# The conditioning products of a block: from two-pass float32 to three passes of split operands

## The chip, the cores and the metric

The kernel runs on one core of one Trainium2 chip. The metric is device time of one launch in microseconds; a lower time is better.

## The reference, cut to what matters

One transformer-like block over x (8 batches x 128 tokens x 256 features, float32). It begins with a conditioning layer: a dense product plus a low-rank adapter chosen per batch, scaled. Its result h0 feeds a scan mixer, then come attention over a paged cache and a feed-forward layer with ternary weights.

```python
def cond(x, W, A, Bm, scalings, adapter_idx):
    H = einsum('btd,od->bto', x, W)
    xa = einsum('btd,brd->btr', x, A[adapter_idx])
    delta = einsum('btr,bor->bto', xa, Bm[adapter_idx])
    return H + delta * scalings[adapter_idx][:, None, None]
x = x + attn(cond(x, ...))        # 32 heads, states decayed by exp(-exp(a_log))
x = x + ffn(cond2(x, ...))
```

## The kernel before, in words

**Layout.** Tokens lie along the free axis, 1024 columns in two halves of 512 (HALF). Features are split in two blocks of 128 partitions (KD = 2). The weights come transposed from the host: aT (adapters), wcT (dense), bT (adapter out), wa (decay rates), and per head group g of 8 the mixer's weights wbc and wxz.

**The front.** All engines' programs are written out by hand, each in its own order, and meet at semaphores. SP issues the loads in order (lines 373 to 389): aT, two blocks of the first half of xT, wcT, the second half of xT, bT, the adapter indices adi, the scalings scal, the table con (729.5 KB: identity, eye, masks and a few narrow columns), kvl, wa, wbc, wxz, gam, woutT, dcol. PE, for each half, multiplies aT by x (L1408), wcT by x (L1414, four products of 512 columns in float32, which the trace shows as eight matmul instructions), waits for the masked adapter activations xam, and adds bT times xam (L1419). DVE makes the mask amask (L879) from adi, scal and one column of con, and with it xam from PSUM (L893, function adapted). ACT copies the finished h0 to h0hi (L634, type fp32r, a rounded float32) and DVE subtracts to get h0lo (L903, low_part). PE then forms the decay logits from wa in three passes, high by high, high by low, low by high (L1426 to L1428), for each half after `pe.wait_ge(s_h0lo, half * 2 + 2)`.

**Between the two low_part pairs** DVE has the first five steps of beta_rows (L911, L915), a running sum over the 16 row blocks of woutT that is used only at the kernel's end; the other eleven come after the decay is written. DVE's address steps (L931 to L956) lie between, with taddr (L937), on which POOL's indirect loads of the tables wait (L446).

**Weights of group 0.** POOL splits wbc and wxz into high and low parts (L436, L438) as soon as each has landed; for later groups ACT and DVE do it (high_bc, high_xz, low_bc, low_xz).

**The decay.** ACT takes exp twice per half (L637, L640) into decT, DVE zeroes one column (L958), SP writes decT to DRAM and reads it back broadcast over partitions (L392, L395), and DVE scans each pair of batches (L966, with eye from con).

**The mixer.** PE projects eight tiles (states, L1442 to L1445, three passes), ACT evicts each one (evict, L648) out of two alternating PSUM banks; then per pair p: products (L1462), gates, inputs and, one pair later, mix (L1501 transposes, L1510), which waits for DVE's products gT (L992). A loop runs this over the eight groups. ACT has a throw-away Silu (L712) ahead of the first eviction, at which the table for Silu is loaded. Projection to the output, attention and the feed-forward layer follow from about 300 us.

Of the kernel before, what the change touches and what calls it, by code (L numbers as in the profile page):

```python
# [16 lines left out]
F32 = mybir.dt.float32  # L17
# [4 lines left out]
ALU = mybir.AluOpType  # L22
ACT = mybir.ActivationFunctionType
AX = mybir.AxisListType

P = 128
B, T, DM = 8, 128, 256
TOK = B * T
HALF = TOK // 2
KD = DM // P  # L30
# [5 lines left out]
FT = DI // P  # L36
# [59 lines left out]
def build(nc, d, out):  # L96
    ctx = ExitStack()
    with ctx:
# [6 lines left out]
        def sems(names):  # L105
            return [sem("s_" + name) for name in names.split()]
# [60 lines left out]

        s_front, s_front2, s_con, s_mid, s_late = sems("front front2 con mid late")
        s_wc, s_xT1, s_bT, s_wain, s_drow = sems("wc xT1 bT wain drow")
# [5 lines left out]
        s_zero, s_ones, s_qall = sems("zero ones qall")  # L175

        s_xa, s_xam, s_h0, s_h0hi, s_h0lo, s_wa = sems("xa xam h0 h0hi h0lo wa")

# [74 lines left out]
        ea = y_flat[0:H, 4352:5376].rearrange("p (b t) -> p b t", b=B)  # L253
        decT = y_flat[0:H, 5376:6400].rearrange("p (b t) -> p b t", b=B)
        g6, g7 = (y_flat[:, g * 2048:(g + 1) * 2048] for g in (6, 7))
        inside, below = (g6[:, n * 576:(n + 1) * 576].rearrange("p (b n) -> p b n", b=B) for n in range(2))
# [114 lines left out]
        def _(sp):  # L371
# [8 lines left out]
            sp.dma_start(scal[:], d["scal"]).then_inc(s_front2, 16)  # L380
            sp.dma_start(con[:], d["con"]).then_inc(s_con, 16)
            sp.dma_start(kvl[:], d["kv_len"].partition_broadcast(P)).then_inc(s_late, 16)
# [45 lines left out]
        def _(pool):  # L428
# [5 lines left out]
            for raw, hi, lo, landed, done in ((wbc, wbc_hi, wbc_lo, s_wbc_in, s_wbc), (wxz, wxz_hi, wxz_lo, s_wxz_in, s_wxz)):  # L434
                pool.wait_ge(landed, 16)
                nc.gpsimd.tensor_tensor(hi[:], raw[:], zero[:].unsqueeze(2).broadcast_to([P, KD, 512]), ALU.add).then_inc(s_hi, 1)  # L436
                pool.wait_ge(s_hi, 1 if raw is wbc else 2)
                nc.gpsimd.tensor_tensor(lo[:], raw[:], hi[:].bitcast(F32), ALU.subtract).then_inc(done, 1)  # L438
# [190 lines left out]
        def _(act):  # L629

            for u in range(4):
                m, half = u % 2, u // 2
                act.wait_ge(s_h0, u + 1)
                nc.scalar.copy(h0hi[:, m, half * HALF:(half + 1) * HALF], bank[:, 2 + u, :]).then_inc(s_h0hi, 1)  # L634
# [76 lines left out]
            act.wait_ge(s_ones, 1)  # L711
            nc.scalar.activation(std[:, 0:1], ones[:, 0:1], ACT.Silu)  # L712
            for u in range(8):
                evict(0, 0, u)
            with act.Fori(0, NG - 1) as g:
                group(g, True)
# [151 lines left out]
        def _(dve):  # L868
            step = Count()
            dve.wait_ge(s_front2, 32)  # L870
            nc.vector.tensor_copy(adf[:], adi[:]).then_inc(s_dve, 1)
            step.next()
            nc.vector.memset(ones[:], 1.0).then_inc(s_ones, 1)
            nc.vector.memset(magic[:, 0:1], MAGIC).then_inc(s_ones, 1)
            nc.vector.memset(magic[:, 1:2], -MAGIC).then_inc(s_ones, 1)
            nc.vector.memset(magic[:, 2:3], -HALF_MAGIC).then_inc(s_ones, 1)
            dve.wait_ge(s_con, 16)
            dve.wait_ge(s_dve, step.now())
# [38 lines left out]

            adapted(0)
            dve.wait_ge(s_wain, 16)
            nc.vector.tensor_copy(wa_hi[:], wa).then_inc(s_dve, 1)  # L920
# [5 lines left out]
            low_part(1)  # L926
            beta_rows(0, 5)
            low_part(2)
# [29 lines left out]
            nc.vector.memset(decT[:, :, 0:1], 0.0).then_inc(s_dec0, 1)  # L958
            beta_rows(5, FT)

# [80 lines left out]
            def rows_written(p):  # L1041
                if p == 1:
# [7 lines left out]
                    nc.vector.scalar_tensor_tensor(wini[:], win[:], -1.0, wz[:], ALU.add, ALU.add).then_inc(s_win, 1)  # L1050

            scans(0, 0, 0, 3)
            dve.wait_ge(s_drow, 16)
# [345 lines left out]
        def _(pe):  # L1399
            pe.sem_inc(s_proj, 16)  # L1400
            pe.sem_inc(s_y, 2)
            for half in range(2):
                hs = slice(half * HALF, (half + 1) * HALF)
                pe.wait_ge(s_xT1, 16) if half else pe.wait_ge(s_front, 16)
                for k in range(KD):
                    if half == 0:
                        pe.wait_ge(s_xT0[k], 16)
                    last = nc.tensor.matmul(bank[:, half, :], aT[:, k, :], xT[:, k, hs],  # L1408
                                            start=k == 0, stop=k == KD - 1)
                last.then_inc(s_xa, 1)  # L1410
                pe.wait_ge(s_wc, 16)
                for m in range(2):
                    for k in range(KD):
                        nc.tensor.matmul(bank[:, 2 + 2 * half + m, :], wcT[:, k, m * P:(m + 1) * P], xT[:, k, hs],  # L1414
                                         start=k == 0, stop=False)
                pe.wait_ge(s_bT, 16)
                pe.wait_ge(s_xam, half + 1)
                for m in range(2):
                    nc.tensor.matmul(bank[:, 2 + 2 * half + m, :], bT[:, m * P:(m + 1) * P], xam[:, hs],  # L1419
                                     start=False, stop=True).then_inc(s_h0, 1)  # L1420
# [435 lines left out]
```

## Time and profile before

| what | us |
|---|---|
| median of 3 runs (lowest to highest) | 483.49 (482.39 to 483.91) |
| the profiled execution's own time | 482.45 |
| its span in the trace | 480.6 |
| PE matmul busy in the span | 442.9 (92%) |
| DVE busy | 347.1 (72%) |
| ACT busy | 240.1 (50%) |
| POOL busy | 133.6 (28%) |

The span is what the trace covers; the profiled execution's own time is 1.85 us longer. Matmuls are pipelined and their ends are modelled, so the distance from one start to the next tells more than the duration shown. A row's bracket names the idle time just ahead of the instruction and what ended it; PEld is PE's loading of the stationary operand, which runs beside the matmuls.

### The profile page before, as it was taken

The page shows a single profiled execution, that of the slowest core. Times are in us where ns is not written, and L with a number is a line of the kernel's source. Part 1 is how long each engine was busy: PE and PEld are TensorE (multiplying, and loading weights), DVE is VectorE, ACT ScalarE, POOL GpSimd, SP SyncE. Part 2 cuts the span into 40 slices and gives each one's busy share as a digit, 9 for nine tenths or more (in the row PEclk, how much of TensorE's full clock was granted, in tenths as well). Part 3 has the DMA queues.
Part 4 walks back from the last instruction along what each step waited for, and adds up shares of the span by engine and source line. Part 5 has one row for each costly group of instructions (what it writes and reads, how often), then busy time and mean ns, then how long its engine had stood idle before and what let it go on. Part 6 is the DMA issues. An engine that isn't in the chain of part 4 may idle for free.

```text
span 480.6 us, 9563 instructions
## 1 busy us (share of the span) xinstructions
PE 442.9 (92%) x3475; PEld 363.6 (76%) x3482; DVE 347.1 (72%) x719; ACT 240.1 (50%) x447; POOL 133.6 (28%) x146
## 2 busy tenths in 40 slices
PE   6889999999999999999999999999999298888874
PEld 2468979879889889889789788888898265565552
DVE  0777784994985877967958947845556667899866
ACT  1253553454454444534535535323154268999972
POOL 1764721422401503303303100335421475000000
PEclk9999999999999999999999999999999759999999
DMA  7547344243323423432322200811100111000000
GB/s 249 222 74 235 105 132 87 55 120 87 78 97 87 131 67 64 131 87 82 104 98 66 44 1 1 302 51 55 45 11 24 38 34 53 2 12 24 13 13 33
DMA packets 26906, 38.63 MB, mean 80 GB/s; under 512 B 2869, under 2 KB 22841, under 8 KB 26496
## 3 DMA queue, kind: packets, MB, share of 16 engines
q1 hardware_dynamic: 25472, 35.98, 25.1%
q0 software_dynamic: 1408, 2.33, 1.9%
q8 instruction: 14, 0.23, 0.2%
q14 instruction: 12, 0.10, 0.1%
HBM read 36.96 MB, written 2.23 MB: 82 GB/s over the span
## 4 chain that ended last, share of the span: by engine, by line
PE 77%; ACT 10%; DVE 4%; DMA 3%; issue 3%; SPq 1%; POOL 0%; POOLq 0%; DVEq 0%; ACTq 0%
PE bank L1543 12%; PE bank L1462 7%; PE bank L1442 7%; PE bank L1510 7%; PE bank L1444 6%; PE bank L1445 6%; PE bank L1477 4%; PE bank L1491 3%; PE bank L1490 3%; PE bank L1489 3%; PE bank L1478 3%; PE bank L1479 3%; PE bank L1501 3%; ACT nwt L816 3%; PE bank L1686 3%
## 5 line engine op out<-in xcount | busy, mean ns | idle before, releaser
L966 DVE TENSOR_TENSOR_SCAN dec<-dec,con 128x1024 f32<-128x1024 f32 x32 | 76.1, 2379 | 2.7 <-DMA dec<-dec_scratch 2.7
L648 ACT COPY bcT<-bank 128x512 f32<-128x512 f32 x64 | 37.5, 588 | 49.5 <-PE bank L1445 49.5
L1543 PE MATMUL bank<-woutT,y_T 128*128 128x257 f32 x256 | 58.0, 380 | 0.0
L992 DVE TENSOR_TENSOR gT<-bank,dec 128x512 f32<-128x512 f32 x64 | 40.8, 680 | 21.1 <-PE bank L1462 20.9
L685 ACT ACTIVATE sz<-bank 128x512 f32<-128x512 f32 x32 | 19.1, 598 | 73.8 <-PE bank L1479 70.4
L1442 PE MATMUL bank<-h0hi,wbc_hi 128*128 128x512 f32 x128 | 52.5, 410 | 0.6 <-ACT bcT L648 0.6
L1543 PEld LDWEIGHTS bank<-woutT,y_T 128*128 128x128 f32 x256 | 47.8, 190 | 6.4
L1444 PE MATMUL bank<-h0lo,wbc_hi 128*128 128x512 f32 x128 | 50.2, 392 | 0.0
L1445 PE MATMUL bank<-h0hi,wbc_lo 128*128 128x512 f32 x128 | 49.9, 390 | 0.0
L1004 DVE TENSOR_TENSOR ysum<-bank,xd 128x512 f32<-128x512 f32 x32 | 22.1, 690 | 34.0 <-PE bank L1510 24.0
L549 POOL TENSOR_SCALAR woutT<-woutT,gam 128x256 f32<-128x256 f32 x16 | 14.8, 924 | 103.8 <-PE bank L1510 103.8
L1477 PE MATMUL bank<-h0hi,wxz_hi 128*128 128x256 f32 x128 | 39.4, 308 | 0.0
L1462 PE MATMUL bank<-bcT 64*128 64x128 f32 x512 | 37.2, 285 | 0.0
L1489 PE MATMUL bank<-wxz_hi,h0hi 128*128 128x256 f32 x128 | 36.2, 283 | 0.0
L1490 PE MATMUL bank<-wxz_lo,h0hi 128*128 128x256 f32 x128 | 36.2, 283 | 0.0
L1491 PE MATMUL bank<-wxz_hi,h0lo 128*128 128x256 f32 x128 | 36.2, 283 | 0.0
L1479 PE MATMUL bank<-h0hi,wxz_lo 128*128 128x256 f32 x128 | 36.1, 282 | 0.0
L1478 PE MATMUL bank<-h0lo,wxz_hi 128*128 128x256 f32 x128 | 36.1, 282 | 0.0
L1462 PEld LDWEIGHTS bank<-bcT 64*128 64x128 f32 x512 | 31.1, 187 | 6.6 <-issue 5.6
L1510 PE MATMUL bank<-gT,x_sb 128*64 128x128 f32 x512 | 35.0, 279 | 0.1
L1442 PEld LDWEIGHTS bank<-h0hi,wbc_hi 128*128 128x128 f32 x128 | 24.0, 187 | 10.2 <-ACT bcT L648 3.3
L1510 PEld LDWEIGHTS bank<-gT,x_sb 128*64 128x64 f32 x512 | 27.3, 136 | 5.5 <-issue 5.2
(250 smaller groups left out, 1000.2 us busy)
## 6 DMA issues: line engine op xcount, KB each, us to landing
dec<-dec_scratch SPq DMA_DIRECT2D x32, 512.0 KB, 5.2
wbc<-in_wbc SPq DMA_DIRECT2D x8, 512.0 KB, 6.1
wxz<-in_wxz SPq DMA_DIRECT2D x8, 512.0 KB, 3.5
woutT<-in_woutT SPq DMA_DIRECT2D x1, 2080.0 KB, 11.3
nwt<-in_w SPq DMA_DIRECT2D x2, 1024.0 KB, 8.7
x<-in_x SPq DMA_DIRECT2D x2, 512.0 KB, 4.7
newkv_scratch<-kvrow SPq DMA_DIRECT2D x8, 128.0 KB, 1.7
out_x<-y_T SPq DMA_DIRECT2D x8, 128.0 KB, 1.7
```

What stands on the lines that cost most here:

```text
L966: nc.vector.tensor_tensor_scan(of, of, eye, 0.0, ALU.mult, ALU.add).then_inc(s_scan, 1)
L1442: nc.tensor.matmul(bank[:, u % 2, :], wbc_hi[:, k, ms], h0hi[:, k, sl], start=k == 0, stop=False)
L1444: nc.tensor.matmul(bank[:, u % 2, :], wbc_hi[:, k, ms], h0lo[:, k, sl], start=False, stop=False)
L1445: last = nc.tensor.matmul(bank[:, u % 2, :], wbc_lo[:, k, ms], h0hi[:, k, sl], start=False, stop=k == KD - 1)
L1462: last = nc.tensor.matmul(bank[:, 2 + 2 * s + e, b * PT + i * T:b * PT + (i + 1) * T], bcT[rows, i, ts], bcT[rows, 2 + i, ts], start=True, ...
L1477: nc.tensor.matmul(to, wxz_hi[:, k, zs], h0hi[:, k, pair], start=k == 0, stop=False)
L1478: nc.tensor.matmul(to, wxz_hi[:, k, zs], h0lo[:, k, pair], start=False, stop=False)
L1489: nc.tensor.matmul(to, h0hi[:, k, ts], wxz_hi[:, k, 0:GW], start=k == 0, stop=False)
L1490: nc.tensor.matmul(to, h0hi[:, k, ts], wxz_lo[:, k, 0:GW], start=False, stop=False)
L1491: last = nc.tensor.matmul(to, h0lo[:, k, ts], wxz_hi[:, k, 0:GW], start=False, stop=k == KD - 1)
L1510: last = nc.tensor.matmul(bank[e * HP:(e + 1) * HP, 6, i * PT + b * T:i * PT + (b + 1) * T], x_sb[:, s, b * GW + h * HP:b * GW + (h + 1) * ...
L1543: last = nc.tensor.matmul(bank[:, 4 + n % 2, 0:DM + 1], y_T[:, c, n * T:(n + 1) * T], woutT[:, c, 0:DM + 1], start=c == 0, stop=c == FT - 1)
```

## The change

The dense products wcT by x are done like the later ones, in three passes over high and low parts, for which ACT rounds x and wcT and DVE subtracts. The parts have no buffers of their own: x's lie in wbc_hi, wbc_lo, wxz_hi and wxz_lo (first half in wbc's, second in wxz's), wcT's in the second half of h0lo. POOL's split of group 0's weights therefore waits for the finished products of a half. The table con is loaded in two parts, its narrow columns (51 of 1459) first, and only the scans wait for the rest. DVE makes its constants first. All 16 steps of beta_rows come after the decay is handed on. ACT's throw-away Silu comes after the first eviction. The products with aT and bT stay in float32.

```diff
--- before.py
+++ after.py
@@ -165,7 +165,7 @@
 
 
 
-        s_front, s_front2, s_con, s_mid, s_late = sems("front front2 con mid late")
+        s_front, s_front2, s_col, s_con, s_mid, s_late = sems("front front2 col con mid late")
         s_wc, s_xT1, s_bT, s_wain, s_drow = sems("wc xT1 bT wain drow")
         s_xT0 = [sem(f"s_xT0_{k}") for k in range(KD)]
         s_wbc_in, s_wxz_in = sems("wbc_in wxz_in")
@@ -174,6 +174,7 @@
 
         s_zero, s_ones, s_qall = sems("zero ones qall")
 
+        s_xh, s_xl, s_wch, s_wcl = sems("xh xl wch wcl")
         s_xa, s_xam, s_h0, s_h0hi, s_h0lo, s_wa = sems("xa xam h0 h0hi h0lo wa")
 
         s_alog, s_dec, s_dec0, s_decd = sems("alog dec dec0 decd")
@@ -252,6 +253,8 @@
         wa = y_flat[:, 4096:4352].rearrange("p (k n) -> p k n", k=KD)
         ea = y_flat[0:H, 4352:5376].rearrange("p (b t) -> p b t", b=B)
         decT = y_flat[0:H, 5376:6400].rearrange("p (b t) -> p b t", b=B)
+        xT_hi, xT_lo = (wbc_hi, wxz_hi), (wbc_lo, wxz_lo)
+        wcT_hi, wcT_lo = h0lo[:, :, HALF:HALF + DM], h0lo[:, :, HALF + DM:TOK]
         g6, g7 = (y_flat[:, g * 2048:(g + 1) * 2048] for g in (6, 7))
         inside, below = (g6[:, n * 576:(n + 1) * 576].rearrange("p (b n) -> p b n", b=B) for n in range(2))
         written_by = [g7[:, n * 576:(n + 1) * 576].rearrange("p (b n) -> p b n", b=B) for n in range(2)]
@@ -378,7 +381,8 @@
             sp.dma_start(bT, d["bT"]).then_inc(s_bT, 16)
             sp.dma_start(adi[:], d["adapter"].partition_broadcast(P)).then_inc(s_front2, 16)
             sp.dma_start(scal[:], d["scal"]).then_inc(s_front2, 16)
-            sp.dma_start(con[:], d["con"]).then_inc(s_con, 16)
+            sp.dma_start(con[:, C_INV:], d["con"][:, C_INV:]).then_inc(s_col, 16)
+            sp.dma_start(con[:, 0:C_INV], d["con"][:, 0:C_INV]).then_inc(s_con, 16)
             sp.dma_start(kvl[:], d["kv_len"].partition_broadcast(P)).then_inc(s_late, 16)
             sp.dma_start(wa, d["wa"]).then_inc(s_wain, 16)
 
@@ -433,6 +437,7 @@
 
             for raw, hi, lo, landed, done in ((wbc, wbc_hi, wbc_lo, s_wbc_in, s_wbc), (wxz, wxz_hi, wxz_lo, s_wxz_in, s_wxz)):
                 pool.wait_ge(landed, 16)
+                pool.wait_ge(s_h0, 2 if raw is wbc else 4)
                 nc.gpsimd.tensor_tensor(hi[:], raw[:], zero[:].unsqueeze(2).broadcast_to([P, KD, 512]), ALU.add).then_inc(s_hi, 1)
                 pool.wait_ge(s_hi, 1 if raw is wbc else 2)
                 nc.gpsimd.tensor_tensor(lo[:], raw[:], hi[:].bitcast(F32), ALU.subtract).then_inc(done, 1)
@@ -628,6 +633,14 @@
         @block.scalar
         def _(act):
 
+            for k in range(KD):
+                act.wait_ge(s_xT0[k], 16)
+                nc.scalar.copy(xT_hi[0][:, k, :], xT[:, k, 0:HALF]).then_inc(s_xh, 1)
+            act.wait_ge(s_wc, 16)
+            nc.scalar.copy(wcT_hi, wcT).then_inc(s_wch, 1)
+            act.wait_ge(s_xT1, 16)
+            for k in range(KD):
+                nc.scalar.copy(xT_hi[1][:, k, :], xT[:, k, HALF:TOK]).then_inc(s_xh, 1)
             for u in range(4):
                 m, half = u % 2, u // 2
                 act.wait_ge(s_h0, u + 1)
@@ -709,9 +722,10 @@
                     squared(g, 3)
 
             act.wait_ge(s_ones, 1)
-            nc.scalar.activation(std[:, 0:1], ones[:, 0:1], ACT.Silu)
             for u in range(8):
                 evict(0, 0, u)
+                if u == 0:
+                    nc.scalar.activation(std[:, 0:1], ones[:, 0:1], ACT.Silu)
             with act.Fori(0, NG - 1) as g:
                 group(g, True)
             group(NG - 1, False)
@@ -867,14 +881,25 @@
         @block.vector
         def _(dve):
             step = Count()
-            dve.wait_ge(s_front2, 32)
-            nc.vector.tensor_copy(adf[:], adi[:]).then_inc(s_dve, 1)
-            step.next()
             nc.vector.memset(ones[:], 1.0).then_inc(s_ones, 1)
             nc.vector.memset(magic[:, 0:1], MAGIC).then_inc(s_ones, 1)
             nc.vector.memset(magic[:, 1:2], -MAGIC).then_inc(s_ones, 1)
             nc.vector.memset(magic[:, 2:3], -HALF_MAGIC).then_inc(s_ones, 1)
-            dve.wait_ge(s_con, 16)
+
+            def low_inputs(u):
+
+                k, sl = u % 2, slice(u // 2 * HALF, (u // 2 + 1) * HALF)
+                dve.wait_ge(s_xh, u + 1)
+                nc.vector.tensor_tensor(xT_lo[u // 2][:, k, :], xT[:, k, sl], xT_hi[u // 2][:, k, :].bitcast(F32), ALU.subtract).then_inc(s_xl, 1)
+
+            low_inputs(0)
+            low_inputs(1)
+            dve.wait_ge(s_wch, 1)
+            nc.vector.tensor_tensor(wcT_lo, wcT, wcT_hi.bitcast(F32), ALU.subtract).then_inc(s_wcl, 1)
+            dve.wait_ge(s_front2, 32)
+            nc.vector.tensor_copy(adf[:], adi[:]).then_inc(s_dve, 1)
+            step.next()
+            dve.wait_ge(s_col, 16)
             dve.wait_ge(s_dve, step.now())
             nc.vector.tensor_scalar(amask[:], adf[:], adapter_of, scal[:, 0:1], ALU.is_equal,
                                     ALU.mult).then_inc(s_dve, 1)
@@ -916,6 +941,8 @@
                                                        ALU.add).then_inc(s_bw, 1)
 
             adapted(0)
+            low_inputs(2)
+            low_inputs(3)
             dve.wait_ge(s_wain, 16)
             nc.vector.tensor_copy(wa_hi[:], wa).then_inc(s_dve, 1)
             dve.wait_ge(s_dve, step.next())
@@ -924,7 +951,6 @@
 
             low_part(0)
             low_part(1)
-            beta_rows(0, 5)
             low_part(2)
             low_part(3)
             dve.wait_ge(s_late, 16)
@@ -956,7 +982,7 @@
             nc.vector.tensor_copy(offf[:], offi[:]).then_inc(s_taddr, 1)
             dve.wait_ge(s_dec, 4)
             nc.vector.memset(decT[:, :, 0:1], 0.0).then_inc(s_dec0, 1)
-            beta_rows(5, FT)
+            beta_rows(0, FT)
 
             def scans(g, n, p0, p1):
 
@@ -1049,6 +1075,7 @@
                     dve.wait_ge(s_dve, step.next())
                     nc.vector.scalar_tensor_tensor(wini[:], win[:], -1.0, wz[:], ALU.add, ALU.add).then_inc(s_win, 1)
 
+            dve.wait_ge(s_con, 16)
             scans(0, 0, 0, 3)
             dve.wait_ge(s_drow, 16)
             skip_scale(0, 0)
@@ -1408,11 +1435,17 @@
                     last = nc.tensor.matmul(bank[:, half, :], aT[:, k, :], xT[:, k, hs],
                                             start=k == 0, stop=k == KD - 1)
                 last.then_inc(s_xa, 1)
-                pe.wait_ge(s_wc, 16)
-                for m in range(2):
-                    for k in range(KD):
-                        nc.tensor.matmul(bank[:, 2 + 2 * half + m, :], wcT[:, k, m * P:(m + 1) * P], xT[:, k, hs],
-                                         start=k == 0, stop=False)
+                pe.wait_ge(s_wch, 1)
+                pe.wait_ge(s_xh, 2 * half + 2)
+                for part, (w, of) in enumerate(((wcT_hi, xT_hi[half]), (wcT_hi, xT_lo[half]), (wcT_lo, xT_hi[half]))):
+                    if part == 1:
+                        pe.wait_ge(s_xl, 2 * half + 2)
+                    if part == 2:
+                        pe.wait_ge(s_wcl, 1)
+                    for m in range(2):
+                        for k in range(KD):
+                            nc.tensor.matmul(bank[:, 2 + 2 * half + m, :], w[:, k, m * P:(m + 1) * P], of[:, k, :],
+                                             start=part + k == 0, stop=False)
                 pe.wait_ge(s_bT, 16)
                 pe.wait_ge(s_xam, half + 1)
                 for m in range(2):
```

## Rows read from the trace of the kernel before

**Rows 1.** Windows: stretch, length, busy PE, PEld, DVE, ACT, POOL, PEclk, DMA:

```profile
38.70:72.70 34.00, 34.00 (x290) 29.49 (x290) 27.82 (x29) 16.28 (x30) 14.97 (x26) 1.00 0.48 143
...
106.70:300.00 193.30, 193.08 (x1682) 168.31 (x1682) 144.87 (x158) 91.04 (x170) 39.31 (x37) 1.00 0.27 76
...
384.00:392.00 8.00, 7.34 (x38) 4.83 (x39) 5.78 (x31) 4.96 (x10) 6.06 (x9) 0.50 0.11 35
```

**Rows 2.** Waits of 0 to 45 us; columns: who, for whom, total us, times, longest:

```profile
PE bank L1419 <- DVE y_T L893: 0.9, 1, 0.9
...
PE bank L1426 <- DVE h0lo L903: 1.7, 1, 1.7
```

**Rows 3.** Timeline, PE; columns: start, us, engine, line, operation, idle before:

```profile
7.13 0.34 PEld L1414 LDWEIGHTS bank<-y_T 128*128 128x128 f32 x1 [0.52 <-issue]
...
7.98 4.38 PE L1414 MATMUL bank<-y_T 128*128 128x512 f32 x8
...
9.62 0.19 PEld L1414 LDWEIGHTS bank<-y_T 128*128 128x128 f32 x1 [0.45 <-issue]
...
13.29 1.95 PE L1419 MATMUL bank<-y_T 128*128 128x512 f32 x4 [0.93 <-DVE y_T L893]
...
16.80 3.60 PE L1414 MATMUL bank<-y_T 128*128 128x512 f32 x8
...
20.23 1.88 PE L1419 MATMUL bank<-y_T 128*128 128x512 f32 x4
```

**Rows 4.** Chain that ended last, around 30 us; columns: start, us, what:

```profile
30.24 0.50 PE bank L1442
...
30.74 0.23 PE bank L1444
```

**Rows 5.** Timeline, DVE's adapter mask:

```profile
9.01 0.17 DVE L871 CAST adf<-adi 128x8 f32<-128x8 int32 x1 [9.01 <-DMA scal<-in_scal]
...
11.54 0.29 DVE L879 TENSOR_SCALAR amask<-adf,con,scal 128x8 f32<-128x8 f32 x1 [2.20 <-DMA con<-in_con]
...
12.45 0.69 DVE L893 TENSOR_TENSOR y_T<-bank,amask 128x512 f32<-128x512 f32 x1 [0.62 <-DVE amask L879]
```

**Rows 6.** Timeline, POOL, ACT, DVE and PE before the decay product's second half:

```profile
17.67 1.89 POOL L436 TENSOR_TENSOR wxz_hi<-wxz,zero 128x1024 fp32r<-128x1024 f32 x1
...
19.64 2.51 POOL L438 TENSOR_TENSOR wxz_lo<-wxz,wxz_hi 128x1024 fp32r<-128x1024 f32 x1
...
22.15 0.59 ACT L634 CAST h0hi<-bank 128x512 fp32r<-128x512 f32 x1 [0.27 <-PE bank L1419]
...
23.91 1.28 DVE L903 TENSOR_TENSOR h0lo<-bank,h0hi 128x512 fp32r<-128x512 f32 x2
...
25.25 0.50 PE L1426 MATMUL bank<-h0hi,wa_hi 128*128 128x512 f32 x1 [1.74 <-DVE h0lo L903]
```

**Rows 7.** One line's instructions, L915; columns: count, ns min/median/max, first to last start:

```profile
L915 DVE SCALAR_TENSOR_TENSOR bw<-woutT,gam,bw x15: 473/485/2450, 20.0 to 33.5; 128x256 f32<-128x256 f32 x15
```

**Rows 8.** Timeline, first states matmul, ACT's table load and first evictions:

```profile
26.75 0.40 PE L1442 MATMUL bank<-h0hi,wbc_hi 128*128 128x512 f32 x1
...
28.22 1.28 ACT L712 ACT_TABLE_LOAD   x1
...
29.62 1.06 ACT L648 COPY bcT<-bank 128x512 f32<-128x512 f32 x2
```

**Rows 9.** Timeline, the decay's way through DVE to the first mix:

```profile
28.26 0.07 DVE L958 MEMSET y_T<- 32x8 f32 x1
...
28.76 5.24 DVE L915 SCALAR_TENSOR_TENSOR bw<-woutT,gam,bw 128x256 f32<-128x256 f32 x10
...
35.80 2.29 DVE L966 TENSOR_TENSOR_SCAN dec<-dec,con 128x1024 f32<-128x1024 f32 x1 [1.81 <-DMA dec<-dec_scratch]
...
43.52 2.48 DVE L992 TENSOR_TENSOR gT<-bank,dec 128x512 f32<-128x512 f32 x4
...
47.37 1.09 PE L1510 MATMUL bank<-gT,x_sb 128*64 128x128 f32 x16
```

## The prediction

> **What bounds the kernel now.** I read the windows by stretch first. From 38.7 to 370 us PE has no idle time worth naming: 34.00 of 34.00 and 193.08 of 193.30 in two of the four stretches that I looked at there, the other two full as well [rows 1]. What comes after 38.7 is a queue behind PE; a microsecond taken out ahead of it should reach the end unless something that PE needs later comes later than PE. All that the change touches lies ahead of 38.7. There I took the list of waits: PE waits 0.9 us for the masked adapter activations and 1.7 us for h0lo [rows 2], and the third wait is the first eviction, at 30.24 [rows 4]. Last, the timeline of PE, by distances between starts. The first half's eight dense instructions begin at 7.98, and the third of them is loaded at 9.62: 0.82 each. In the second half eight take 16.80 to 20.23: 0.43 each [rows 3]. So PE runs at its lower level (1.2 GHz) to about 9.6 and at the higher (2.4 GHz) from there; that the rise falls there I read from the spacing, after 5 us of uninterrupted matmuls.
>
> **The change, part by part.** All numbers are against the profiled execution, 482.45 us (span 480.6 and 1.85 around it), which lies 1.04 under the median of 483.49.
>
> **1. Dense products, first half.** Eight float32 instructions become twelve passes. The nearest row for one pass is a states matmul of the same shape, 0.23 at the higher level [rows 4]; at the lower I estimate twice that, 0.44 to 0.46, since the float32 instruction doubled too. From 7.98 to 9.6 some 3.6 passes fit, the other 8.4 take 1.9, so the products end at 11.5. Before, the next step (bT by xam) began at 13.29 [rows 3], because DVE had amask only at 11.54, when the whole of con was there, and xam 1.75 after that [rows 5]. Now amask waits for the narrow piece of con. It is queued right behind scal, which was in at 9.01 [rows 5]; as late as the whole of con it can't be, as that stands behind it, so it lands between 9.01 and 11.54. I take 9.4, since scal with the same 128 rows is the nearest. Then xam is there at 9.4 + 1.75 = 11.15, just ahead of PE. **13.29 to 11.5: -1.8 us**, bounds 0 (piece as late as con) and -2.0.
> The preparations don't show: ACT rounds in 0.59 per 512 columns, DVE subtracts in 0.64 [rows 6]. PE began on wcT's load at 7.13 [rows 3], so wcT is there by then and its rounded copy by 7.75, under the adapter products that last to 7.98. If that cover were gone, 0.6 would be added. DVE's four subtractions lie in its former idle time ahead of 9.0 and behind the first xam; they need 2.6 us and have until the second half's dense products, 11.5 + 8 x 0.43 = 14.9.
> DMAs: con in two pieces is one issue more on SP; the eight up to scal were issued and in by 9.01 [rows 5], so one takes 1.1 at most. kvl, wa, wbc, wxz, gam, woutT and dcol all move back by it. The steps that read woutT began by 20.0 [rows 7] and now begin at 24, and wbc's parts are wanted at 22.5; no cost.
>
> **2. Dense products, second half.** 12 x 0.23 = 2.76 for 20.23 - 16.80 = 3.43: **-0.7 us**. Its bT step then ends at about 19.4 (11.5, three float32 steps of 4 x 0.43 and the 2.76), where before it did at 20.23 + 1.72 = 21.95.
>
> **3. beta_rows out of the front.** The last h0hi was ready at 22.15 + 0.59 = 22.74, yet DVE began its pair of h0lo at 23.91 and PE its second half at 25.25 [rows 6]: five steps were ahead of it. One step takes 0.485, but the longest took 2.45 [rows 7], begun while POOL held its low part of wxz from 19.64 to 22.15 [rows 6]. Without them the last h0lo is ready at 22.74 + 0.64 and a little, 23.45, just when PE's first half ends: **-1.8 us**; bounds -1.5 and -1.8.
>
> **4. Silu's table after the first eviction.** The table load ran 28.22 to 29.50 with eviction behind it at 29.62, and PE resumed at 30.24 [rows 8, 4]. Two tiles of 6 x 0.23 after the start at 26.75 it could have gone on at 29.5, and the restart's first matmul takes 0.50, not 0.23: 1.0 lost. Now the first eviction is through early, and the second waits for table and Silu: about 3 x 1.37 after the first states matmul, where PE reaches the third wait within 0.1. Between nothing and the same loss again I take 0.3 left: **-0.7 us**.
>
> **5. POOL's two new waits.** Group 0's wbc split waits for its landing, as before, and now for the first half's h0 too, 11.5 + 1.7 = 13.2. It takes as long as wxz's, 1.89 + 2.51 [rows 6]; begun as late as 18 it would still be done for the states at 22.5. wxz's split moves from 17.67 to about 19.6 and ends at 24.1; gates want it at 35. Queued behind it are POOL's table loads, which need taddr too, and that came only after the last h0lo, 23.91 + 1.28 = 25.2 [rows 6]; no cost. What is new is its neighbour: it now lies over DVE's address steps, 21 to 23. taddr reads two buffers in SBUF, as L915 does, and L915 was held until POOL's operation ended [rows 7, 6]. Bounds: nothing, or taddr held to 24.1, which moves the decay's handing on by 1.6.
> The Trainium skill, SBUF — State Buffer, section Who interferes with whom, says that a VectorE instruction with two SBUF inputs and a GpSimd one that reads SBUF exclude each other for a whole instruction. By it taddr would be held; the trace agrees with the rule on L915's 2.45.
>
> **6. beta_rows behind the decay, and the decay's way.** The decay goes 4.3 earlier (parts 1 to 3). DVE's memset moves from 28.26 to 24.0, now with 16 steps behind it instead of 11. Ten took 5.24 beside POOL's table loads [rows 9], so 16 take 8.3: to 32.3. The first scan, at 35.80 on its DMA [rows 9], could begin at 31.5; it begins at 32.3, and the scans after it are again DMA-bound: gT moves from 43.52 to about 39.3. PE wants gT's first two (1.3 us) at its first mix, 47.37 less 5.0 = 42.4 [rows 9]: 1.8 in hand. With taddr held, 0.2 in hand. **0**. What is late next is nothing up to the first mix.
>
> **Sum:** -1.8 - 0.7 - 1.8 - 0.7 = -5.0; 482.45 becomes 477.45, and as the median lies 1.04 over the profiled execution, **478.5 us**. A measurement of this kernel can tell 0.3% (1.45 us) from no change.
>
> **Rivals.**
> **A, the narrow piece is late.** It has 128 rows of 204 bytes and may come no sooner than con did. Part 1 falls away: 478.5 + 1.8 = 480.3. For it: the queue was already full at that time, con took from 9.0 to 11.5. Against: scal's 128 rows of 4 bytes came through the same queue by 9.01 [rows 5]. Chance 0.12.
> The Trainium skill, DMA: Bandwidth & Descriptors, section Specifications, puts the least transfer for full rate at 512 bytes, which speaks against rows of 204. No run here yet shows such a load beside con.
> **B, DVE becomes the bound in the decay, slower.** The 16 beta steps stand between memset and scan. Were each held by POOL as the longest was for part of its time, their end would move; from the end of the steps to gT's first two it is 3 scans of 2.3, a copy of 0.15 and 1.3, so 8.4 us, and beyond 34.0 PE waits. Slower than before it is from 38.9 on, at 0.93 per step; at 1.0 per step (24.05 + 16 = 40) PE waits 6.0, +1.0 in all: 484.5. For it: rows of 2.45. Against: ten of them took 0.52 each beside the table loads, and POOL's splits end by 24.1. Chance of that 0.04; that it eats only a part (up to 2 us, 479 to 480.5) 0.06.
> **C, given back at the end.** PE's granted clock is 0.50 in 384 to 392, with 7.34 of 8 us busy [rows 1]: the lower level, after the wait for the attention's DMAs. If the rise comes later there, work at half speed grows: 3.5 us of full-speed work more at the lower level leave 482.0, no measurable change. For it: the stretch is there, and its end isn't tied to anything in the program. Against: all of that section moves as a whole. Chance 0.06. It can as well come sooner.
>
> **How the numbers follow.** The forecast has 0.72, A 0.12, B 0.10 (0.06 still faster, 0.04 slower), C 0.06. Faster by over 0.3%: 0.72 + 0.12 + 0.06 = 0.90; within: 0.06; slower: 0.04. The range takes the bounds of parts 3 and 4 (half a microsecond either way), the scatter of the three runs (1.1 under the median) and A with 0.6 over it: 476.9 to 480.9. It leaves out C and B's bad end.
>
> **What would show it.** In the changed profile: the bT step starts at about 11.5, with no wait on xam; amask starts at 9.4 or a little later; twelve passes of 0.23 in the second half; no pause ahead of the second decay product; the first states matmul at about 22.5 and not 26.75; the first products at about 33.7, not 38.7; POOL's wxz split over taddr, which may show 0.17 or up to 2.6; the first mix at 42.4 with no wait for gT. The prediction is wrong if PE stays at its lower level past 10, if amask starts at 11 or later, or if PE, gapless from 38.7 before, shows a pause in the first group or more time in 370 to 480.

## The result, and the profile after

| | before | changed |
|---|---|---|
| median of 8 runs each, us (lowest to highest) | 483.48 (481.82 to 484.62) | 478.69 (477.31 to 481.25) |
| profiled execution, own time / span | 482.45 / 480.6 | 479.18 / 477.4 |
| PE / DVE / ACT / POOL busy | 442.9 / 347.1 / 240.1 / 133.6 | 443.6 / 350.0 / 243.1 / 131.7 |

The ratio is 0.9900, 95% interval 0.9881 to 0.9918. Run once more on another chip the changed kernel had 477.98 (4 runs) beside 483.07: 0.9896, 0.9881 to 0.9911. So 4.8 to 5.1 us went, about 1%. The two profiled executions differ by 3.3 only: that of before lies 1.0 below its median, that of after 0.5 above.

The timeline of the changed kernel's front (start, us, engine, line, operation, count, idle before):

```profile
9.53 0.29 DVE L904 TENSOR_SCALAR amask<-adf,con,scal 128x8 f32<-128x8 f32 x1 [0.75 <-DMA con<-in_con]
9.80 1.45 PE L1447 MATMUL bank<-wbc_lo,h0lo 128*128 128x512 f32 x4
...
11.08 1.09 PE L1447 MATMUL bank<-wbc_hi,h0lo 128*128 128x512 f32 x4
12.01 1.88 PE L1452 MATMUL bank<-y_T 128*128 128x512 f32 x4
...
17.27 1.07 PE L1447 MATMUL bank<-wxz_hi,h0lo 128*128 128x512 f32 x4
18.18 1.88 PE L1452 MATMUL bank<-y_T 128*128 128x512 f32 x4
...
20.20 1.90 POOL L441 TENSOR_TENSOR wxz_hi<-wxz,zero 128x1024 fp32r<-128x1024 f32 x1 [1.77 <-PE bank L1452]
...
21.32 0.81 DVE L957 TENSOR_SCALAR kvs<-kvl 128x8 int32<-128x8 int32 x1
21.46 0.50 PE L1459 MATMUL bank<-h0hi,wa_hi 128*128 128x512 f32 x1
...
22.04 0.16 DVE L959 CAST kvf<-kvl 128x8 f32<-128x8 int32 x1
...
22.18 2.40 POOL L443 TENSOR_TENSOR wxz_lo<-wxz,wxz_hi 128x1024 fp32r<-128x1024 f32 x1
22.23 2.37 DVE L961 CAST kvsf<-kvs 128x8 f32<-128x8 int32 x1
...
22.97 0.40 PE L1475 MATMUL bank<-h0hi,wbc_hi 128*128 128x512 f32 x1
...
24.64 0.17 DVE L963 TENSOR_TENSOR taddr<-kvsf,con 128x8 int32<-128x8 f32 x1
...
26.17 0.07 DVE L984 MEMSET y_T<- 32x8 f32 x1
...
27.24 0.50 PE L1475 MATMUL bank<-h0hi,wbc_hi 128*128 128x512 f32 x1
...
34.26 1.16 PE L1495 MATMUL bank<-bcT 64*128 64x128 f32 x16
...
40.27 2.29 DVE L992 TENSOR_TENSOR_SCAN dec<-dec,con 128x1024 f32<-128x1024 f32 x1 [1.45 <-DMA dec<-dec_scratch]
...
43.87 1.09 PE L1543 MATMUL bank<-gT,x_sb 128*64 128x128 f32 x16 [0.80 <-DVE gT L1018]
```

Against the rows of before: the first bT product 13.29 to 12.01 [rows 3]; the last four passes of the second half in 0.91 (17.27 to 18.18), 0.23 each as the states had [rows 4]; the second decay product 25.25 to 21.46 [rows 6]; the first states matmul 26.75 to 22.97; PE's pause for the table load now ahead of the fourth tile, where it costs 0.4, and not ahead of the third, where it cost 1.0 (both counted as in the prediction, with the slower first matmul behind the pause, [rows 8]); the first products 38.62 to 34.26, 4.4 earlier. Then the first mix waits 0.80 for gT and begins 3.5 earlier (47.37 to 43.87, [rows 9]). The row of the first products before:

```profile
38.62 1.16 PE L1462 MATMUL bank<-bcT 64*128 64x128 f32 x16
```

Behind the first mix PE is full again, as the first window says. The other two, of before and of the changed kernel, go from PE's first matmul behind the attention's DMA wait to the first product with woT, the attention's output weights (columns as in [rows 1]):

```profile
102.00:296.00 194.00, 193.78 (x1684) 168.81 (x1684) 145.96 (x158) 91.09 (x170) 38.16 (x37) 1.00 0.30 76
...
382.75:399.36 16.61, 14.76 (x104) 9.83 (x104) 9.16 (x45) 11.37 (x24) 13.51 (x16) 0.62 0.14 38
...
378.95:396.09 17.14, 15.33 (x105) 10.01 (x105) 9.16 (x45) 11.45 (x24) 13.77 (x17) 0.59 0.12 37
```

The same work begins there 3.8 earlier than before and ends 3.3 earlier: it took 17.14 us in place of 16.61, at a mean granted clock of 0.59 in place of 0.62. So half a microsecond was given back in that stretch.

### The profile page after: what moved, and what is told of

Same layout as the page of the kernel before. It is cut to its first block, busy times and chain, and to the rows that moved or that the text cites. A ratio compares the mean times of both kernels' runs of the same rounds, so it can differ in the third digit from the quotient of the medians.

```text
span 477.4 us, 9602 instructions
## 1 busy us (share of the span) xinstructions
PE 443.6 (93%) x3490; PEld 365.9 (77%) x3490; DVE 350.0 (73%) x724; ACT 243.1 (51%) x452; POOL 131.7 (28%) x146
## 4 chain that ended last, share of the span: by engine, by line
PE 77%; ACT 9%; DVE 4%; DMA 4%; issue 4%; SPq 0%; POOL 0%; DVEq 0%; POOLq 0%; ACTq 0%
PE bank L1576 12%; PE bank L1495 7%; PE bank L1543 7%; PE bank L1475 6%; PE bank L1477 5%; PE bank L1478 5%; PE bank L1510 4%; PE bank L1524 3%; PE bank L1523 3%; PE bank L1522 3%; PE bank L1511 3%; PE bank L1512 3%; PE bank L1534 3%; ACT nwt L830 3%; PE bank L1719 3%
```

## The experiments

Twelve runs: the changed kernel once more, and eleven kernels built from it. The ratios are to the kernel before on the same chip; runs 1, 2, 4 and 5 share a chip, so do 6 to 9, and so do 3 and 10 to 12. For comparison: the changed kernel has 0.9900 and 0.9896. Beside each median, of 4 to 12 executions, stands the profile of one execution.

**1. Dense products in float32 again.**

```diff
-for part, (w, of) in enumerate(((wcT_hi, xT_hi[half]), (wcT_hi, xT_lo[half]), (wcT_lo, xT_hi[half]))):
-    ...
+for m in range(2):
+    for k in range(KD):
+        nc.tensor.matmul(bank[:, 2 + 2 * half + m, :], wcT[:, k, m * P:(m + 1) * P], xT[:, k, hs],
+                         start=k == 0, stop=False)
```

> The changed kernel with its dense products back in float32 (eight instructions a half in place of twelve passes); the splitting on ACT and DVE and all waits stay. Theory 1, PE's own work bounds the front: the second half's products take 3.43 us again in place of 2.73 (+0.7); in the first half they end some 0.7 later at the clock that the changed profile shows (lower level to about 10.7); together +1.4, 480.1 us, and the first states matmul starts at about 24.4 instead of 22.97. Theory 2, the way of the decay through DVE and the DMAs bounds the front, and PE's time is only waiting there: the median stays within 0.5 of 478.7, and the wait for gT ahead of the first mix, 0.80 in the changed profile, shrinks to nothing.

Measured: 479.13 us, 0.9909 (0.9890 to 0.9928). Its timeline:

```profile
11.94 1.88 PE L1450 MATMUL bank<-y_T 128*128 128x512 f32 x4
...
15.37 3.60 PE L1443 MATMUL bank<-y_T 128*128 128x512 f32 x8
...
18.81 1.88 PE L1450 MATMUL bank<-y_T 128*128 128x512 f32 x4
...
43.63 1.09 PE L1541 MATMUL bank<-gT,x_sb 128*64 128x128 f32 x16
```

The second half costs 3.44 again (15.37 to 18.81). In the first half the clock rose early here, at 8.9, and even float32 was done at 11.94, when xam had been there for a while. The difference to the changed kernel is 0.4 to 1.2 by medians. They alone do not decide, since theory 2's "within 0.5 of 478.7" holds for 479.13 as well. The trace speaks for theory 1: the first mix comes at 43.63 with no wait ahead of it, 1.15 behind the profile of run 6 (42.48), of which the second half is 0.7. The first half cost less than expected, as the clock rose early in this profile. The part that gives the change its name is a small part of its 5 us.

**2. The five beta steps back in their place.**

```diff
 low_part(1)
+beta_rows(0, 5)
 low_part(2)
```

> The changed kernel with the first five steps of beta_rows back between the two pairs of low_part. Theory 1, the steps cost what they cost before: the second decay product waits about 1.8 longer, 480.5 us. Theory 2, POOL's split of wxz, which now begins at 20.2 us, holds the steps (two buffers read in SBUF) while it runs, for each of its two operations: the last h0lo comes at 25 to 27 us instead of 21.4, PE's second half of the decay product as late, +4 to +6, 482.7 to 484.7 us, so that the change with this one part left out would bring nothing or next to it. In the trace single steps of 1.5 us or more would show it.

Measured: 485.77 us, 1.0048 (1.0029 to 1.0067), slower than the kernel before. Its timeline, then the same with PE's weight loads:

```profile
19.74 1.91 POOL L441 TENSOR_TENSOR wxz_hi<-wxz,zero 128x1024 fp32r<-128x1024 f32 x1 [1.79 <-PE bank L1453]
...
19.94 5.52 DVE L940 SCALAR_TENSOR_TENSOR bw<-woutT,gam,bw 128x256 f32<-128x256 f32 x4
...
21.73 2.40 POOL L443 TENSOR_TENSOR wxz_lo<-wxz,wxz_hi 128x1024 fp32r<-128x1024 f32 x1
...
25.37 1.28 DVE L928 TENSOR_TENSOR h0lo<-bank,h0hi 128x512 fp32r<-128x512 f32 x2
...
26.71 0.80 PE L1460 MATMUL bank<-h0hi,wa_hi 128*128 128x512 f32 x1 [5.72 <-DVE h0lo L928]
```

```profile
31.57 0.33 PEld L1476 LDWEIGHTS bank<-h0hi,wbc_hi 128*128 128x128 f32 x1
32.00 0.19 PEld L1478 LDWEIGHTS bank<-h0lo,wbc_hi 128*128 128x128 f32 x1
32.23 0.19 PEld L1479 LDWEIGHTS bank<-h0hi,wbc_lo 128*128 128x128 f32 x1
```

Four steps take 5.52 beside POOL's split of wxz, where four alone take 2.05 (run 3). PE is idle 5.72, and then runs at its lower level, 0.43 a pass, from 26.71 to 32.0: 12 passes, 2.4 us more. Theory 2, and worse than it, since the clock was not in it.

**3. The same, with POOL's split of wxz out of the way.**

```diff
 low_part(1)
+beta_rows(0, 5)
 low_part(2)
 pool.wait_ge(s_h0, 2 if raw is wbc else 4)
+if raw is wxz:
+    pool.wait_ge(s_h0lo, 4)
```

> The changed kernel with the first five beta_rows back ahead of the second low_part pair, as in the run that came to 485.8 us, but with POOL's split of wxz held until the last h0lo is done. Theory 1, POOL's operations held the steps, and PE's idle time of 5.7 us then cost it its clock: now a step takes 0.5, the last h0lo comes at 23.6 to 24.0, PE waits about 2.5 and keeps the higher level, 480.3 us. Theory 2, it was the five steps and their load themselves: 485 us again.

Measured: 482.38 us, 0.9976 (0.9961 to 0.9991), between the two theories. Its timeline:

```profile
20.35 0.35 DVE L938 TENSOR_SCALAR bw<-woutT,gam 128x256 f32<-128x256 f32 x1 [3.32 <-DMA woutT<-in_woutT]
20.74 2.05 DVE L942 SCALAR_TENSOR_TENSOR bw<-woutT,gam,bw 128x256 f32<-128x256 f32 x4
22.70 1.28 DVE L930 TENSOR_TENSOR h0lo<-bank,h0hi 128x512 fp32r<-128x512 f32 x2
...
24.04 0.80 PE L1462 MATMUL bank<-h0hi,wa_hi 128*128 128x512 f32 x1 [3.07 <-DVE h0lo L930]
```

The steps are back at 0.5 each, so POOL's operations did hold them. But PE's clock fell after 3.07 us of idle time too: its passes came at 0.43 up to 29.8. Theory 1 had it keep the higher level. By medians the steps, unheld, cost 3.7 to 4.4 against the changed kernel: the 3.07 of waiting and the passes at half speed. Part of the waiting is not the steps' own: they begin only when woutT has landed, at 20.35, 1.0 after the h0hi that DVE could have gone on with (19.33). The hold adds 3.4 (485.77 less 482.38, on two chips).

**4. The throw-away Silu ahead of the first eviction again.**

```diff
+nc.scalar.activation(std[:, 0:1], ones[:, 0:1], ACT.Silu)
 for u in range(8):
     evict(0, 0, u)
-    if u == 0:
-        nc.scalar.activation(std[:, 0:1], ones[:, 0:1], ACT.Silu)
```

> The changed kernel with the throw-away Silu, and so the table load, back ahead of the first eviction. Theory 1, PE bounds all the way: PE stops after two tiles as it did before, 1.0 lost in place of 0.43, +0.6, 479.3 us. Theory 2, ahead of the first mix PE waits 0.80 for gT anyway: the 0.6 goes into that wait, which falls to about 0.2, and the median stays within 0.2 of 478.7. The trace decides: pause after the second tile, and the idle time ahead of the first mix's matmuls.

Measured: 478.09 us, 0.9891 (0.9871 to 0.9910): no difference to the changed kernel. Its timeline:

```profile
11.60 1.96 PE L1451 MATMUL bank<-y_T 128*128 128x512 f32 x4 [0.40 <-DVE y_T L917]
...
26.13 0.50 PE L1474 MATMUL bank<-h0hi,wbc_hi 128*128 128x512 f32 x1 [0.59 <-ACT bcT L661]
...
43.26 1.09 PE L1542 MATMUL bank<-gT,x_sb 128*64 128x128 f32 x16
```

The pause after the second tile is back (0.59, and the slower restart). But no wait for gT followed that could have swallowed it, as theory 2 would have it. The trace speaks for 0.6, the medians for 0; with a scatter of half a microsecond and more this stays open.

**5. con in one piece.**

```diff
-sp.dma_start(con[:, C_INV:], d["con"][:, C_INV:]).then_inc(s_col, 16)
-sp.dma_start(con[:, 0:C_INV], d["con"][:, 0:C_INV]).then_inc(s_con, 16)
+sp.dma_start(con[:], d["con"]).then_inc(s_con, 16)
```

> The changed kernel with con loaded in one piece again, amask waiting for the whole of it. Theory 1, the narrow piece matters: amask at about 11.5 instead of 9.53, xam 1.75 later, the first bT product at 13.3 instead of 12.1, +1.1 to +1.3, 479.9 us. Theory 2, the three passes fill the time up to there and the piece matters little: below +0.4, 479.1 us or less; that needs amask earlier than 10.6.

Measured: 479.61 us, 0.9922 (0.9903 to 0.9940). Its timeline:

```profile
11.52 0.29 DVE L903 TENSOR_SCALAR amask<-adf,con,scal 128x8 f32<-128x8 f32 x1 [1.99 <-DMA con<-in_con]
...
13.27 1.95 PE L1451 MATMUL bank<-y_T 128*128 128x512 f32 x4 [1.76 <-DVE y_T L917]
```

Theory 1: PE's bT is back at 13.27 with 1.76 of waiting, as before the change; by medians +0.9 to +1.6. All its six times (479.23 to 480.03) lie above all six of run 4 (477.58 to 478.78) on the same chip.

**6. The changed kernel again.**

> The changed kernel itself once more, as the measure for the other three of this call. 478.7 us within the scatter of its eight earlier runs (477.3 to 481.3). If the 0.80 of waiting for gT ahead of the first mix belongs to the kernel, it shows again; if it was the third decay transfer landing late in that one execution (40.27 us), it is gone here, as in three of the four kernels run so far.

Measured: 477.98 us, 0.9896. Its timeline:

```profile
11.44 1.88 PE L1452 MATMUL bank<-y_T 128*128 128x512 f32 x4
...
42.48 1.09 PE L1543 MATMUL bank<-gT,x_sb 128*64 128x128 f32 x16
```

No wait for gT: the 0.80 was that execution's late transfer (third scan at 40.27, here at 38.60). Here the first mix stands 4.89 ahead of [rows 9].

**7. Small matmuls ahead of the first.**

```diff
+pe.wait_ge(s_ones, 1)
+for _ in range(7):
+    nc.tensor.matmul(bank[:, 7, 0:P], ones[:], ones[:], start=True, stop=True)
```

> The changed kernel with seven small matmuls of the constant ones into an unused bank ahead of the first real one, from about 1 us to 4.5 us, while PE waits for x anyway; no result uses them. Theory 1, what ends the first half is the clock: its rise comes at 5 to 7 us instead of 8.6 to 10.7, the passes end by about 10 and everything comes some 1.5 earlier, 477.2 us. Theory 2, what ends the first half is xam (amask at 9.5 to 9.8 and 1.8 more): the passes end earlier, PE then waits for xam up to 1.3, the first bT product starts at 11.3 to 11.6 as in the kernels where the clock rose early, -0.3, 478.4 us, and the median's scatter gets smaller.

Measured: 478.19 us, 0.9896 (0.9881 to 0.9911): no difference. Its timeline:

```profile
1.07 3.33 PE L1431 MATMUL bank<-ones 128*128 128x128 f32 x14 [1.07 <-DVE magic L887]
...
11.18 1.95 PE L1455 MATMUL bank<-y_T 128*128 128x512 f32 x4 [0.76 <-DVE y_T L918]
...
312.64 0.73 PE L1617 MATMUL bank<-wqkv_hi,x1l 128*128 128x512 f32 x2 [0.98 <-DVE x1l L1235]
```

Theory 2: the passes now run at the higher level throughout and end by 10.4, and PE waits for xam until 11.18 (0.76). A second wait showed at 312 us, behind nrow, of which more below.

**8. The decay handed on ahead of the address steps.**

```diff
+dve.wait_ge(s_dec, 4)
+nc.vector.memset(decT[:, :, 0:1], 0.0).then_inc(s_dec0, 1)
 dve.wait_ge(s_late, 16)
 ...
-dve.wait_ge(s_dec, 4)
-nc.vector.memset(decT[:, :, 0:1], 0.0).then_inc(s_dec0, 1)
 beta_rows(0, FT)
```

> The changed kernel with DVE's address steps behind the memset that hands on the decay instead of ahead of it. Theory 1, POOL's split of wxz holds those steps (0.81 and 2.37 us for steps that took 0.16) and so the decay: now the memset comes at 24.4 to 24.6 instead of 26.2, the decay loads 1.7 earlier, gT ends at least 1 us ahead of PE's first mix. As PE was nearly never late there, the time stays within 0.4 of the changed kernel, below if at all. Theory 2, the decay bounds the first mix in most executions: -0.6 to -0.9. The steps, no longer beside POOL's split, should each take 0.16 to 0.23 again.

Measured: 478.28 us, 0.9904 (0.9890 to 0.9917). Its timeline:

```profile
24.35 0.16 DVE L959 TENSOR_SCALAR kvs<-kvl 128x8 int32<-128x8 int32 x1 [3.06 <-issue]
24.36 0.07 DVE L957 MEMSET y_T<- 32x8 f32 x1
```

Theory 1: the steps take 0.16 again once POOL is done, the decay leaves 1.8 earlier than in the profile of after (1.3 earlier than in run 6), and it brings nothing, since PE was not late at the first mix.

**9. Both, and the small loads issued ahead of x's second half.**

```diff
+sp.dma_start(adi[:], d["adapter"].partition_broadcast(P)).then_inc(s_front2, 16)
+sp.dma_start(scal[:], d["scal"]).then_inc(s_front2, 16)
+sp.dma_start(con[:, C_INV:], d["con"][:, C_INV:]).then_inc(s_col, 16)
 sp.dma_start(xT[:, :, HALF:TOK], d["xT"][:, :, HALF:TOK]).then_inc(s_xT1, 16)
```

> The changed kernel with three edits: the small matmuls ahead, the address steps behind the decay's memset, and the small loads (adapter indices, scalings, narrow piece of con) issued ahead of the second half of x. If theory 2 of the small matmuls is right, xam is what is left: amask by 7.5 to 8.0, xam at 9.3, first bT product at 9.8 to 10.2 instead of 11.4 to 12.0; -1.5 to -2.0 to the end, 476.8 us. If the order of the loads does not matter, amask stays at 9.5 and the time at that of the kernel with small matmuls alone.

Measured: 477.99 us, 0.9892 (0.9877 to 0.9907). Its timeline:

```profile
10.04 1.88 PE L1455 MATMUL bank<-y_T 128*128 128x512 f32 x4
...
41.80 1.09 PE L1546 MATMUL bank<-gT,x_sb 128*64 128x128 f32 x16 [0.69 <-DVE gT L1018]
...
309.29 0.20 DVE L1143 TENSOR_SCALAR nrow<-nrow 128x64 f32<-128x64 f32 x1 [3.05 <-DMA nrow<-in_nrow]
...
311.81 0.74 PE L1617 MATMUL bank<-wqkv_hi,x1l 128*128 128x512 f32 x2 [0.61 <-DVE x1l L1235]
```

The front did what was expected: amask at 7.68, bT at 10.04, 1.4 ahead of run 6. The time did not. At the first mix 0.69 goes into a wait for gT, as DVE now stands with its 16 steps and three scans in the way; the rest goes at 312, where DVE waits for nrow.

**10 and 11. nrow ahead of w1 and w2,** in the changed kernel alone, and on top of run 9.

```diff
+sp.dma_start(nrow[:].rearrange("p a n -> p (a n)"), d["nrow"].partition_broadcast(P)).then_inc(s_nrow, 16)
 sp.dma_start(w1, d["w1"]).then_inc(s_w1in, 16)
```

> The changed kernel with one edit far from the change: the 32 KB load nrow issued ahead of the two 1 MB loads w1 and w2, not behind them. In all profiles so far DVE waits 1.8 to 3.2 us for nrow at about 310 us, and in the two where it came over 10.5 us after its issue PE then waited 0.6 to 1.0 for x1l. Theory 1, that wait is hidden in most executions and costs only when the load is late: within 0.3 of the changed kernel (478.0), DVE's wait gone. Theory 2, it costs in all: -0.5 or more.

> The kernel with small matmuls ahead, early hand-on of the decay and reordered small loads, with nrow ahead of w1 and w2 as well. Its first mix came 0.7 earlier than the changed kernel's, and the gain was gone at 312 us in a wait behind nrow. Theory 1, nrow took it: 477.3 us (-0.7 against the changed kernel's 478.0), with no wait of PE between 296 and 370. Theory 2, the gain is lost in the section after 370 as well, 478.0.

Measured: alone 477.82 us, 0.9887 (0.9865 to 0.9909), no difference; on top of run 9 476.62 us, 0.9861 (0.9840 to 0.9882), 1.4 less than run 9 and 1.2 less than run 10. DVE's wait is gone in both; in the second it shows here, followed by the attention stretch (as in the windows above) of run 9 and of run 11:

```profile
306.51 0.18 DVE L1143 TENSOR_SCALAR nrow<-nrow 128x64 f32<-128x64 f32 x1
...
377.76:395.05 17.29, 15.48 (x104) 10.07 (x104) 9.16 (x45) 11.45 (x24) 13.92 (x17) 0.59 0.13 37
...
377.08:393.56 16.48, 14.44 (x104) 9.53 (x104) 9.17 (x45) 11.34 (x24) 13.37 (x16) 0.64 0.13 38
```

Theory 1 both times: the wait was hidden where nrow was there some 10 us after its issue (10.15 at most, in run 3), and cost PE time where it took 10.65 and 11.16, as in runs 9 and 7. But not all of the 1.4 is nrow's. The two profiled executions are 1.48 apart; between the first mix, which came 0.13 later in run 11, and the matmuls at 366 us, which came 0.75 earlier, 0.9 was gained; 0.8 was gained in the attention stretch, 16.48 in place of 17.29, which the edit does not touch and whose length varies between executions. So the trace gives nrow about 0.9, and theory 1's 0.7 was nearer than the medians say.

**12. On top of that, beta_rows spread.**

```diff
-beta_rows(0, FT)
+beta_rows(0, 8)
...
-with dve.Fori(0, 4) as g:
+group(0, True, lambda p: beta_rows(8 + 2 * p, 10 + 2 * p))
+with dve.Fori(1, 4) as g:
     group(g, True)
```

> The kernel of the run before with beta_rows split: eight steps after the decay's memset, two behind each pair of the first group, which DVE runs outside its loop. Ahead of the first mix PE waited 0.69 for gT because DVE's 16 steps ended at 33.8 and three scans follow. Theory 1, DVE's own queue is the bound there: the scans begin on their DMA at 30 to 31, the wait goes, and the time falls by another 0.7 to 476.6 us. Theory 2, the transfers of the decay bound the scans at once: the third lands as late as before and less than 0.3 is gained.

Measured: 476.50 us, 0.9858 (0.9835 to 0.9882). Its timeline:

```profile
30.92 4.47 DVE L992 TENSOR_TENSOR_SCAN dec<-dec,con 128x1024 f32<-128x1024 f32 x2 [1.05 <-DMA dec<-dec_scratch]
...
41.66 1.09 PE L1547 MATMUL bank<-gT,x_sb 128*64 128x128 f32 x16
```

The wait for gT is gone and the scans follow their DMA, as theory 1 has it; the median moved by 0.1 only, and 0.7 was forecast. In this profile the first mix comes 0.3 earlier than in run 11 (41.66 for 41.93): bT came 0.4 later (10.51 for 10.14), as it waited 0.26 for its own load. What the spreading is worth in the medians is not shown. The last two kernels are the best measured, some 1.4 to 2.2 us under the changed kernel; their intervals only just touch its own.

## Why the prediction was right

The time, 478.5, is 0.2 from the median of 478.69 and 0.5 from the later 477.98, and the sum of -5.0 lies between the 4.8 and 5.1 that the medians give. That it is so close is in part luck. The sum was made for one execution, which was to end at 477.45; the two profiled ones ended at 479.18 and 478.07. All three of the prediction's own signs of being wrong showed in the profile of after: PE was at its lower level past 10 (the four passes from 9.80 took 1.28 us), it paused 0.80 in the first group, and the section behind 370 took 0.4 more (367.14 to 477.4, where it was 370.78 to 480.6). In run 6 only the last remained (0.5). Step by step:

- **Part 1, first half (-1.8).** bT came at 12.01 in the profile of after, -1.3, and at 11.44 in that of run 6, -1.85. The step took the clock's rise from one execution, at 9.6. Among ten profiles without small matmuls it lies between about 8.2 and 10.7, read from the spacing of PE's weight loads. Where it is earliest (runs 2 and 4), PE waits 0.4 for xam and bT starts at 11.43 and 11.60; where it is latest (the profile of after, run 8), the passes are the bound and bT starts at 12.01 and 11.89. The two limits lie so close that the error stayed under 0.6; run 7 took the clock away and found xam right behind. The narrow piece landed where it was put, next to scal; rival A is out. The Trainium skill's rule of 512 bytes (DMA: Bandwidth & Descriptors, Specifications) had no price that shows here: 204-byte rows were in at 9.53 at the latest in the profile of after, where scal was in at 8.61.
- **Part 2 (-0.7).** 2.73 for 3.43 (three groups of four passes at 0.91), as forecast, and 3.44 again in run 1.
- **Part 3 (-1.8).** PE's wait for h0lo fell from 1.74 to 0.2 and a restart (last pass of the first half at 21.06, next at 21.46). The amount came out, but not what the part is worth in the changed kernel. Put back into the changed kernel the five steps cost 7.1 to 7.8 us, since POOL's split, moved by part 5, now lies over them: 3.4 of that, by medians, are the hold (run 3), the rest is the wait for woutT, the steps' own time and PE's clock, which falls in the gap. The forecast weighed the hold for the address steps only. The change needs this part: without it it is slower than the kernel before.
- **Part 4 (-0.7).** By the trace 1.0 became 0.4, -0.6; the medians of run 4 do not show it.
- **Part 5.** POOL's neighbour on DVE came true, with other victims. taddr, with two inputs in SBUF, took 0.17, as it came last. kvs took 0.81 and kvsf 2.37, each until POOL's operation ended, and kvf slipped through the gap between the two with 0.16; kvs and kvsf have one input each. Run 8 frees them: 0.16. The Trainium skill, SBUF — State Buffer, Who interferes with whom, also lists copy, cast and tensor_scalar as operations that can take both ports; the trace agrees, and the forecast had used the other half of that rule.
- **Part 6 (0).** The decay left at 26.17, 2.2 after the unheld forecast and 0.6 after the held one. The 0.2 in hand was about right: no wait in runs 1, 4 to 8 and 10, and 0.80 in the profile of after, where the third transfer landed late (40.27). Rival B, its slow form, is out: 15 steps took 7.91, 0.53 each.
- **Rival C.** It came true in small. From the first matmul behind the attention's DMA wait to the first product with woT PE took 16.61 before, 17.14 in the profile of after and 17.20 in run 6: 0.5 was given back. It does not follow the change: in the profiles of the twelve runs the same stretch took 16.11 to 17.29. That spread of 1.2 us is as large as many of the differences between these runs; what sets it is open.

So the forecast was right in its sum and in the way there for parts 1, 2 and, by the trace, 4. In part 3 it had the right amount, but took it for independent of part 5, which it is not; and half a microsecond of what rival C describes is in both profiles of the changed kernel.

## What to carry to other kernels

Before moving an operation of POOL, list what DVE does at its new place: small casts and scalar operations were held here until POOL's operation ended (0.81 and 2.37 us in place of 0.16), and where PE waited for DVE (3.07 and 5.72 us) its clock went as well. A sum of undone parts is not the sum of the parts: the step that cost 1.8 before cost over 7 once its neighbour had moved, and an edit that brought nothing alone (nrow) brought about 0.9 in the trace once the front was faster. After every gain look for the next wait in the whole span, not only around the edit; it was 270 us away. And before a difference of a microsecond between two runs is put down to an edit, compare the stretches that the edit does not touch.

## What the runs showed of the hardware that was not expected

- PE's clock rose, from one execution to another, at between about 8.2 and 10.7, with first matmuls at 4.44 to 4.84 and much the same work behind them. With matmuls from 1.07 on, the passes from 7 us were all at the higher level.
- After 1.74 us of idle time PE went on at 0.23 a pass (six passes from 25.25 to 26.75, the first of them 0.34, [rows 6, 8]); after 3.07 and after 5.72 its passes came at 0.43 for some 5 to 6 us.
- A 32 KB load behind two of 1 MB in the same queue took 9.5 to 11.2 us from its issue to DVE's use of it in eleven profiles, and PE waited only in the two where it took longest: not up to 10.15, 0.61 at 10.65 and 0.98 at 11.16. Both of these have the small matmuls ahead; whether that is chance is not shown. Issued ahead of the two, it landed 7.0 us after its issue, and PE did not wait.
- The stretch behind the attention's DMA wait took 16.11 to 17.29 us in fourteen profiles with the same work, and the longer ones show the lower mean granted clock (0.64 in 16.48 us, 0.62 in 16.61, 0.59 in 17.14 and 17.29).
